# A Winograd-style convolution at the head of an eight-core layer: first taps fetched between input windows, products reordered, row pitch 344

### What does this kernel compute?

```python
def attn(inputs):                       # layer norm of x goes in, N=2, L=4096, Dm=4096
    x = lax.conv_general_dilated(inputs, conv_w, (1,), 'SAME', ('NWC','WIO','NWC')) + conv_b  # 3 taps, 4096 -> 3072
    q, k, v = jnp.split(x, 3, axis=-1)
    ...                                 # heads, block-causal softmax in blocks of 128, output projections
x = x + layernorm(attn(layernorm(x)))
x = x + layernorm(ffn(layernorm(x)))    # gate, up, down with low-rank terms, hidden 11008
```

### What does the change do?

Three of the tap loads are issued between the input windows' loads, after windows 4, 6 and 8. VectorE makes the sums of step 0 before the last window's copies, and those of step 1 after them. In the second and third step of each chunk the products with `raw` come ahead of those with `gsum`; in the fourth they come before the last eight. A new semaphore `cv_r` tells the end of the `raw` products in these three steps, and the next load into that buffer waits for it and for the sums made from it, not for the whole step. Rows of `vt` are 344 elements apart, 342 of them used, and two buffers move by 640 bytes. Two semaphores of the output combination are merged into one.

```diff
+VCOLS = 344
-O_GSUM = 109440
-O_G1 = 127872
+O_GSUM = 110080
+O_G1 = 128512
-    vt = carve("vt", O_V, [128, 5 * DC * NTR], BF16).rearrange("p (i c t) -> p i c t", i=5, c=DC)
+    vt = carve("vt", O_V, [128, 5 * DC * VCOLS], BF16).rearrange("p (i c t) -> p i c t", i=5, c=DC)
...
-                pe.wait_ge(S["gs"], 2 * (n + 1))
-                for i, (v, src) in enumerate(((1, u4[:, 0]), (2, u4[:, 2]), (3, u4[:, 1]), (0, w4[:, 1]), (4, w4[:, 0]))):
+                prods = ((0, 1, u4[:, 0]), (1, 2, u4[:, 2]), (2, 3, u4[:, 1]), (3, 0, w4[:, 1]), (4, 4, w4[:, 0]))
+                order = (0, 1, 2, 3, 4) if j == 0 else (0, 1, 3, 4, 2) if j == CJ - 1 else (3, 4, 0, 1, 2)
+                for i in order:
+                    bank, v, src = prods[i]
+                    if i == 0:
+                        pe.wait_ge(S["gs"], 2 * (n + 1))
...
-                        m = pe.matmul(cv_bank(cc, i)[:, 0:NTR], src[:, d, :], vt[:, v, dc, :],
+                        m = pe.matmul(cv_bank(cc, bank)[:, 0:NTR], src[:, d, :], vt[:, v, dc, 0:NTR],
...
+                    if i == 4 and order[-1] != 4:
+                        m.then_inc(S["cv_r"], 1)
                 m.then_inc(S["conv"], 1)
...
                 v_sums(ve, 0)
-                v_sums(ve, 1)
             v_transform_out(ve, w)
...
-        for n in range(2, N_CONV):
+        for n in range(1, N_CONV):
             v_sums(ve, n)
-            if n % CJ == 1:
+            if n > 1 and n % CJ == 1:
...
         if n >= RAW_SLOTS:
-            sy.wait_ge(S["conv"], n - RAW_SLOTS + 1)
+            p = n - RAW_SLOTS
+            sy.wait_ge(S["gs"], 2 * (p + 1))
+            if p % CJ == 0:
+                sy.wait_ge(S["conv"], p + 1)
+            else:
+                sy.wait_ge(S["cv_r"], p - p // CJ)
...
+            if w in (4, 6, 8):
+                y_raw(sy, w // 2 - 2)
-        for n in range(N_CONV):
+        for n in range(RAW_SLOTS, N_CONV):
             y_raw(sy, n)
```

More of the change, by code:

```diff
@@ L251, in build_nc @@
     BT = [b.bitcast(BF16) for b in B]
-    names = ("gp a_bn a_ag a_va a_sd a_ri a_nm a_ap a_mm a_ea a_ed gx gs_u gs_p gs conv cv_m cv_t cv_a cv_b cv_y "
+    names = ("gp a_bn a_ag a_va a_sd a_ri a_nm a_ap a_mm a_ea a_ed gx gs_u gs_p gs conv cv_r cv_m cv_t cv_b cv_y "
              "cg cge vg vge pbu pbc sc mx ex rc pn pt ptc av avc wog woe "
@@ L797, in v_conv_out @@
         ve.wait_ge(S["conv"], CJ * (cc + 1))
-        ve.scalar_tensor_tensor(tc[:, :], ta[:, :], 0.5, tc[:, :], op0=ALU.mult, op1=ALU.add).then_inc(S["cv_a"], 1)
+        ve.scalar_tensor_tensor(tc[:, :], ta[:, :], 0.5, tc[:, :], op0=ALU.mult, op1=ALU.add).then_inc(S["cv_b"], 1)
         ve.scalar_tensor_tensor(tb[:, :], ta[:, :], 0.25, tb[:, :], op0=ALU.mult, op1=ALU.add).then_inc(S["cv_b"], 1)
-        ve.wait_ge(S["cv_b"], 4 * cc + 1)
+        ve.wait_ge(S["cv_b"], 5 * cc + 2)
         ve.scalar_tensor_tensor(ta[:, :], ta[:, :], 0.75, tb[:, :], op0=ALU.mult, op1=ALU.add).then_inc(S["cv_b"], 1)
-        ve.wait_ge(S["cv_a"], cc + 1)
+        ve.wait_ge(S["cv_b"], 5 * cc + 1)
         ve.scalar_tensor_tensor(y[:, 1::3], m3[:, 0:341], 2.0 / 9.0, tc[:, 0:341], op0=ALU.mult,
                                 op1=ALU.add).then_inc(S["cv_y"], 1)
-        ve.wait_ge(S["cv_b"], 4 * cc + 2)
+        ve.wait_ge(S["cv_b"], 5 * cc + 3)
         ve.scalar_tensor_tensor(ta[:, :], m3, 1.0 / 9.0, ta[:, :], op0=ALU.mult, op1=ALU.add).then_inc(S["cv_b"], 1)
         ve.scalar_tensor_tensor(tb[:, :], m3, 4.0 / 9.0, tb[:, :], op0=ALU.mult, op1=ALU.add).then_inc(S["cv_b"], 1)
-        ve.wait_ge(S["cv_b"], 4 * cc + 4)
+        ve.wait_ge(S["cv_b"], 5 * cc + 5)
         ve.tensor_tensor(y[:, 0::3], ta[:, :], m0, op=ALU.add).then_inc(S["cv_y"], 1)
```

### Where does the old version spend its time?

How to read it: one execution, slowest core, us unless ns; L and a number is a source line. 1 busy time by engine, 2 the same in 40 slices (tenths; PEclk the granted TensorE clock), 3 DMA queues, 4 the chain that set the end, 5 groups by cost and what they waited for, 6 DMA issues and landing times.

```text
span 4338.5 us, 69433 instructions; the slowest of 8 cores (4321.9 to 4338.5 us)
## 1 busy us (share of the span) xinstructions
PE 4169.5 (96%) x25598; PEld 2406.4 (55%) x25598; DVE 2596.7 (60%) x5000; ACT 849.3 (20%) x1388; POOL 22.0 (1%) x18
## 2 busy tenths in 40 slices
PE   4999999899999999999999999999999999999995
PEld 3666665444444444444444444444448888588884
DVE  7677776588555555555455555555546666567665
ACT  7455552563000100001100001000000000010002
POOL 1000000000000000000000000000000000000000
PEclk7999999999999999999999999999999999999997
DMA  6334434264444444444444444444475655877778
GB/s 203 124 125 132 132 125 149 71 224 166 143 137 142 143 133 139 146 137 143 133 139 143 140 139 143 134 143 141 137 240 179 181 176 177 275 208 216 214 213 293
DMA packets 223875, 701.98 MB, mean 162 GB/s; under 512 B 20022, under 2 KB 36150, under 8 KB 214454
## 3 DMA queue, kind: packets, MB, share of 16 engines
q1 hardware_dynamic: 191596, 649.35, 48.1%
q10 hardware_dynamic: 31952, 48.18, 3.1%
HBM read 633.23 MB, written 64.23 MB: 161 GB/s over the span
## 4 chain that ended last, share of the span: by engine, by line
PE 83%; DVE 6%; DMA 5%; issue 3%; ACT 2%; POOL 0%; DVEq 0%; SPq 0%; ACTq 0%; POOLq 0%
PE bank L586 27%; PE bank L689 21%; PE bank L560 7%; PE bank L565 7%; PE bank L571 7%; PE bank L374 4%; PE bank L527 3%; PE bank L660 3%; DMA raw<-conv_s 3%; DMA wring<-dn_s 2%; DVE gsum L790 1%; PE bank L395 1%; DVE gsum L786 1%; PE bank L459 1%; PE bank L593 1%
## 5 line engine op out<-in xcount | busy, mean ns | idle before, releaser
L586 PE MATMUL bank<-xln,usb 128*128 128x512 bf16 x5504 | 1209.3, 379 | 1.6 <-DVE usb L1058 1.6
L586 PEld LDWEIGHTS bank<-xln,usb 128*128 128x128 bf16 x5504 | 535.1, 98 | 650.9 <-issue 11.6
L689 PE MATMUL bank<-hset,wsum 128*128 128x256 bf16 x6020 | 710.2, 273 | 0.0
L689 PEld LDWEIGHTS bank<-hset,wsum 128*128 128x128 bf16 x6020 | 590.5, 98 | 69.7
L1056 DVE TENSOR_TENSOR usb<-rawb 128x512 bf16<-128x512 bf16 x344 | 145.7, 424 | 463.3 <-PE bank L586 267.8
L374 PE MATMUL bank<-vt,gsum 128*128 128x342 bf16 x2304 | 355.5, 309 | 33.8 <-DVE gsum L790 20.1
L560 PE MATMUL bank<-sx,rawa 128*128 128x512 bf16 x1376 | 326.0, 380 | 0.1
L571 PE MATMUL bank<-sx,usa 128*128 128x512 bf16 x1376 | 325.1, 379 | 0.0
L565 PE MATMUL bank<-sx,rawa 128*128 128x512 bf16 x1376 | 325.1, 379 | 0.0
L689 PE MATMUL bank<-hset,wring 128*128 128x256 bf16 x2408 | 314.9, 273 | 7.6 <-DMA wring<-dn_s 7.4
L374 PEld LDWEIGHTS bank<-vt,gsum 128*128 128x128 bf16 x2304 | 223.4, 98 | 154.3 <-issue 41.9
(11 more groups left out here) (185 smaller groups left out, 3913.5 us busy)
## 6 DMA issues: line engine op xcount, KB each, us to landing
wring<-dn_s SPq DMA_DIRECT2D x320, 512.0 KB, 3.9
rawb<-gu_s SPq DMA_DIRECT2D x258, 512.0 KB, 3.6
rawa<-gu_s SPq DMA_DIRECT2D x172, 512.0 KB, 4.5
raw<-conv_s SPq DMA_DIRECT2D x96, 768.0 KB, 4.3
rawb<-gu_s SPq DMA_DIRECT2D x86, 544.0 KB, 3.8
hid_d<-hstage ACTq DMA_DIRECT2D x43, 512.0 KB, 2.8
hset<-hid_d SPq DMA_DIRECT2D x20, 1024.0 KB, 10.4
xw<-xs SPq DMA_DIRECT2D x18, 1024.0 KB, 7.7
```

The source lines that it names most:

```text
L586: m = pe.matmul(bank[:, :], u2(n, quad)[:, k * 128:(k + 1) * 128], rhs[:, 4 * i + k, :], start=(i == 0 and k == 0), stop=False)
L689: m = pe.matmul(bank[:, h * 256:(h + 1) * 256], src[:, q * c * 128 + i * 128:q * c * 128 + (i + 1) * 128], hset[g][:, i * 1792 + s * 256:i ...
```

### How long did it take before?

| | before |
|---|---|
| median of 3 runs | 4343.78 us (4341.44 to 4344.21) |
| profiled execution: time, span | 4340.02 us, 4338.5 us |
| PE busy in the span | 4169.5 us (96%) |
| DVE busy, ACT busy | 2596.7 us (60%), 849.3 us (20%) |
| convolution products with `gsum` | 355.5 us busy, 33.8 us idle before them |
| convolution products with `raw` | 241.0 us busy, 0.5 us idle before them |

### Did it help?

Change in run time: -1.0%.

The time fell from 4342.61 us (median of 4, 4340.67 to 4344.21) to 4297.58 us (median of 4, 4296.42 to 4303.5), by 45.0 us. The ratio is 0.9900, its 95% interval 0.9887 to 0.9913, which is 38 to 49 us. The forecast was 4315 us, 4306 to 4328 us: the direction was right, the gain was larger than the range allowed.

What follows compares the result with a forecast made beforehand. TensorE was taken to bound the kernel nearly everywhere. The sum 12.5 - 1.5 + 18 = 29 us took 4343.8 to 4315 us, range 4306 to 4328 us.

Steps and rivals of the forecast that it cites:

- The wider pitch: Rows of transformed input in the convolution: the prediction said it changes no count of columns and gave it nothing.
- The waits for the sums: Third step of each chunk: TensorE waits 20.1 us in 23 waits for gsum sums; raw-tap products first would remove 18.
- The fear that the fourth step would take over the wait: Strongest opposing case: with input windows delayed too, the wait moves there in every chunk, ending about 4346 us; slower 0.02.
- The start of the convolution: TensorE idles 13.67 us between input transform and convolution; about 12.5 us would return, against a 1.5 us charge.
- the late landing of the first taps: Before the convolution: VectorE waits for GpSimd's multiples, starting only at 83.92 us because first tap rows follow all input windows.
- The 1.5 us charged for delayed input windows: Input transform: 768 KB of taps go between window loads; ScalarE paces a window at 8.67 us, VectorE has little to spare.

### Why was the prediction wrong in size?

The kernel became 45.0 us faster, not 29. The main cause of the gain is the new order of products in the convolution. It ended 23 waits of TensorE for combined taps, which before cost 22.6 us in the mean of the cores and now cost 1.8 us. With the old order and the old release of tap buffers put back, and all else changed, they cost 28.4 us and the kernel took 4324.3 us; with the old release put back alone they cost 3.5 us and the kernel took 4296.2 and 4300.0 us. So the order does it, and the earlier reloading of tap buffers adds about 2 us in the convolution.

Point by point, as means of the eight cores in the profiled executions:

1. **The wider pitch was given nothing, on the ground that it changes no count of columns. This step failed.** A product of 342 columns follows the one before after 146.87 ns with rows 684 bytes apart and after 145.00 ns with rows 688 bytes apart. Some 3,760 products behind the first two steps times 1.87 ns are 7.0 us; with the pitch alone put back to 342 the convolution grew from 559.2 to 566.3 us. The uneven rows could be seen in the trace of before, though not in the mean of a group (308 ns either way): 40 products took 5.87 us there, and single products followed each other after 144 ns from every fourth row and after about 148 ns from the three between. The Trainium skill, in "TensorE: Matmul & The Clock Gate", section "Back-to-back issue gap", gives N / 2.4 + 2.5 ns as the gap of an isolated matmul of N columns at full clock, and says that for large N this is too much for a stream of weight loads and matmuls. An estimate by that formula for 342 columns is 145.0 ns; this stream meets it after the change (145.00 ns) and exceeds it before (146.87 ns). The Trainium skill, in "SBUF — State Buffer", section "Specifications (TRN2)", gives SBUF lines of 16 bytes and a penalty for each crossing to a new one; the period of four rows, which is that of 12 bytes modulo 16, agrees with lines of that size. The number of lines crossed does not explain the cost: if the first row starts on a multiple of 16 bytes, a row that starts 4 bytes past one touches 43 pieces of 16 bytes, as many as one that starts on it, and its products are as slow (147.5 to 147.8 ns) as those at 8 and 12 bytes, which touch 44.

2. **The waits for the sums were taken as 20.1 us, of which 18 would go. The mechanism was right, the term too small: 20.8 us went.** The combined taps of the third step are now ready 4.1 us before they are needed, in the mean. The profile counts an idle time from the modelled end of the product before, 308 ns after its start, while unbroken products start 147 ns apart. A wait listed as 1.10 us was 1.41 us from start to start and cost 1.26 us, 0.16 us more than listed, 23 times over. The fear that the fourth step would take over the wait held for about three of 24 chunks per core and 1.8 us, which is all that is left of the waits.

3. **The start of the convolution was to come 11 us sooner. It came 10.4 us sooner, at 96.83 and not 107.25 us; but the reason was half wrong.** The prediction named the late landing of the first taps first. With the taps loaded late and only the second set of sums moved behind the copies, the start was 99.47 us: by this the move gives 7.8 us and the early landing 2.6 us. Three kernels with early loads that ran in the same session as that one started at 95.3 to 95.4 us, which would give the early landing 4.1 us and leave the move 6.3; either way the move is the larger part. The 1.5 us charged for delayed input windows are not borne out: in the mean of the cores the last window's products began at 90.07 and not 88.05 us, 0.6 us of that being a later begin of the first window, but in those three kernels at 88.5 to 88.7 us, no later than with the late loads. So the near number is in part luck.

4. **Not in the sum: the first 80 products took 12.35 us, not 13.74 us,** of which 0.15 us is the pitch. The rest goes with the clock, which was full from the start on four cores, as told below. It is in part chance: in three other kernels with as little idle time before them the 80 products took 12.75 to 13.09 us.

These terms are 10.4 + 20.8 + 7.0 + 1.4 = 39.6 us at the end of the convolution. Behind it the mean core gained 1.1 us, which makes 40.7 us (4331.2 to 4290.6 us). The other 4 us to 45.0 us lie between the mean core and the slowest one in several runs: from the end of the convolution to the end of the kernel the cores took 3629 to 3641 us before and 3632 to 3638 us after, and the interval of the result, 38 to 49 us, holds both numbers. No run isolated that part, and it is left unexplained. So of the 16 us by which the forecast fell short, the pitch made 7.0, the waits 2.8, the first products 1.4 and the part behind the convolution 1.1, the start took 0.6 back, and some 4 stay open.

The parts do not simply add. With the wider pitch and the old order the waits were 28.4 us and not 22.6 us, so 5.8 of 7.0 us were lost again. The sums for the third step follow the end of the third step before through a load, ScalarE's multiples and VectorE's work, 18.3 us in both kernels, and faster products only reach the wait sooner. As these two kernels differ in more than the pitch, the size is not isolated. The pitch pays in full because the order removed that wait.

### What carries over to other kernels?

Divide the time between starts of groups by the count of products, and compare that with the best rate that the same kernel shows: an excess of one per cent that repeats with the row index is a matter of where rows start, and a pitch that is a multiple of 16 bytes removed it here. When a wait comes once per chunk, look first for work in the same step that does not need the late operand and put it ahead; that removed nearly all of it here, while faster products ahead of the wait seem mostly to have lengthened it. Before moving a load, ask whether its consumer merely stands in the wrong place in a queue.

### What did the hardware show beside?

Where a row starts matters to TensorE's rate: with rows 684 bytes apart products follow after 144 ns from every fourth row and after 147.5 to 148.2 ns from the three between, and with rows 688 bytes apart after 145.0 ns from all. As 688 is a multiple of 16 and not of 32, every second row is off a multiple of 32 bytes there, at no cost.

The clock at the start differed from core to core. Before, TensorE stood idle 13 to 15 us ahead of the convolution, its granted clock on the slowest core was 0.50 in the first 3.3 us (1.2 of 2.4 GHz), and on every core 9 to 18 products followed each other after some 285 ns. After, with some 1.5 us idle, four of eight cores began at the full clock and had no such product, and the other four had 8 to 11. In three variants of the changed kernel with the same 1.4 to 1.6 us idle two or three cores of eight had none; with the tap loads put back behind the windows, and 4.9 to 6.3 us idle, every core had 8 to 20. The rows of two cores after the change, in the stretch 98 to 103 us (PE, PEld, DVE, ACT, POOL busy, granted clock, DMA share, GB/s), first a core that began slow, then one that did not:

```profile
98.00:103.00 5.00, 5.00 (x30) 3.15 (x29) 4.90 (x7) 0.77 (x1) 0.00 (x0) 0.82 0.00 0
...
98.00:103.00 5.00, 4.67 (x33) 3.19 (x34) 5.00 (x8) 2.34 (x3) 0.00 (x0) 1.00 0.00 0
```
